# Preparation, attention and projection of the next batch placed inside the feed-forward loop

## The diff under test

- The feed-forward loop of batch b holds the whole front of batch b+1. Its first 12 chunks (PC = 12) take the 32 units of preparation, up to three to a chunk; chunks 12 to 29 take the heads, one a chunk, with the weighing two chunks behind the maxima; chunks 29 to 31 take projection, residual and layer norm. A chunk has 12 slots, after every third matmul, and at each slot a piece of the other batch may stand.
- While a feed-forward runs, its sums and gate and up hold six banks, so the front of batches 1 to 3 has the two banks of ringA alone. Batch 0 uses all eight as before, with no feed-forward beside it.
- gelu: one ScalarE instruction becomes Square (ScalarE), (sq + 1) * gate (VectorE), Tanh (ScalarE), (th + 1) * gate (VectorE).
- All low halves of the exponentials are taken on GpSimd.
- The k and v rows of the last 16 context rows are computed once for all batches, in the setup, and go through DRAM into the bias rows.
- The loops over batches are unrolled.

```diff
+PC = 12
+        STEPS = [range(j * NC // (3 * PC), (j + 1) * NC // (3 * PC)) for j in range(3 * PC)]
@@ tensor
+            def attend(b, t, s):
+                if s == 0 and t in (6, 10, 14):
+                    turn_ctx(b, (t - 6) // 4)
+                if s in (0, 3, 5, 7) and 1 <= t <= H:
+                    score(b, t - 1, (0, 3, 5, 7).index(s))
+                if s in (1, 2, 4, 6) and t < H:
+                    score_max(b, t, (1, 2, 4, 6).index(s))
+                if s == 8 and t < H:
+                    turn_max(b, t)
+                if s == 9 and 2 <= t <= H + 1:
+                    weigh(b, t - 2, 0)
+                if s == 11 and 2 <= t <= H + 1:
+                    weigh(b, t - 2, 1)
...
+            def aside(b, c, s):
+                if b == B:
+                    return
+                if c >= PC:
+                    attend(b, c - PC, s)
+                elif s % 4 == 3:
+                    for p in STEPS[3 * c + s // 4]:
+                        prepare(b, p)
+
+            def gate_up(b, c, m):
...
+                for k in range(KT):
+                    for e, (wl, xl) in enumerate(((0, 0), (0, 1), (1, 0))):
+                        j = pe.matmul(ringB[:, m, :], w[:, wl, m, k, :], xT[:, xl, k, :],
+                                      start=(k == 0 and e == 0), stop=(k == KT - 1 and e == 2))
+                    if k == KT - 1:
+                        j.then_inc(u_full if m else g_full, 1)
+                    aside(b + 1, c, m * KT + k)
...
+            for b in range(B):
+                pe.wait_ge(tl_free, (b + 1) * TT)
+                pe.wait_ge(s_of, 2 * (b + 1) * H)
+                for c in range(NC):
+                    gate_up(b, c, 0)
+                    gate_up(b, c, 1)
+                    if c > 0:
+                        down(b, c - 1, c)
...
+                down(b, NC - 1, None)
@@ scalar
-                    act.activation(gl[:, n, :], ringB[:, 0, :], ACT.Gelu_apprx_tanh,
-                                   scale=dg[:, bass.ds(c, 1)]).then_inc(g_free, 1)
+            def square(i):
...
+                act.activation(gl[:, i % R, :], ringB[:, 0, :], ACT.Square, scale=dsq[:, i % NC:i % NC + 1]).then_inc(s_sqr, 1)
+
+            def tanh(i):
+                act.wait_ge(s_arg, i + 1)
+                act.activation(gl[:, i % R, :], gl[:, i % R, :], ACT.Tanh, scale=dth[:, i % NC:i % NC + 1]).then_inc(s_th, 1)
...
+                        if 1 <= t <= H:
+                            exps(a, t - 1, 0)
+                        square(i)
+                        if 1 <= t <= H:
+                            exps(a, t - 1, 1)
+                        tanh(i)
+                        if 1 <= t <= H:
+                            exps(a, t - 1, 2)
+                        if t < H:
+                            max_row(a, t)
+                        if 1 <= t <= H:
+                            exps(a, t - 1, 3)
...
+                        high(i)
@@ vector
+            def argument(i):
+                dve.wait_ge(s_sqr, i + 1)
+                dve.scalar_tensor_tensor(gl[:, i % R, :], gl[:, i % R, :], 1.0, ringB[:, 0, :],
+                                         ALU.add, ALU.mult).then_inc(s_arg, 1)
+
+            def gated(i):
+                dve.wait_ge(s_th, i + 1)
+                dve.scalar_tensor_tensor(gl[:, i % R, :], gl[:, i % R, :], 1.0, ringB[:, 0, :],
+                                         ALU.add, ALU.mult).then_inc(g_free, 1)
+
+            def inner(i):
...
+                dve.scalar_tensor_tensor(it[:, i % R, :], ringB[:, 1, :], GATED, gl[:, i % R, :],
+                                         ALU.mult, ALU.mult).then_inc(s_it, 1)
```

More of the change, by code:

```diff
@@ L400, in _ @@
-            with sp.Fori(0, B - 1) as b:
-                batch(b, False)
-            batch(B - 1, True)
+            dca_rows(0)
+            next_y(1)
+            for i in range(R):
+                weights(i)
+            dca_rows(1)
+            for b in range(B):
+                for c in range(NC):
+                    if c == 0 and b + 1 < B:
+                        sp.wait_ge(s_l2, (b + 1) * TT)
+                        sp.dma_start(xn[:, :, :], x[b + 1].rearrange("(t p) d -> p t d", p=P)).then_inc(s_xl, 16)
+                        if b > 0:
+                            sp.wait_ge(s_out, 16 * TT * b)
+                        sp.dma_start(xs[:, (b + 1) % 2, :, :],
+                                     x[b + 1].rearrange("(t p) d -> p t d", p=P)).then_inc(s_x, 16)
+                    if c == 20 and b + 2 < B:
+                        next_y(b + 2)
+                        dca_rows(b + 2)
+                    if b * NC + c + R < B * NC:
+                        weights(b * NC + c + R)
+                for i, tt in enumerate(OST):
+                    sp.wait_ge(s_ost, b * TT + i + 1)
+                    sp.dma_start(out[b, tt * P:(tt + 1) * P, :], xs[:, b % 2, tt, :]).then_inc(s_out, 16)
@@ L440, in inverse_root @@
                 pool.tensor_tensor(v, v, mhalf[:, 0:n], ALU.pow).then_inc(s_rstd, 1)
-            pool.sem_inc(s_pl[0], 1)
-            inverse_root(rstd[:, :], TT, 1)
[L445 to L465, removed]
@@ L467, in _, with biased, lows @@
-            with pool.Fori(0, B - 1) as b:
-                batch(b, False)
-            batch(B - 1, True)
+            def biased(b, tt):
+                if tt == 0:
+                    pool.wait_ge(s_x, b * 16 + 16)
+                    pool.wait_ge(s_bo, 1)
+                pool.tensor_tensor(xs[:, b % 2, tt, :], xs[:, b % 2, tt, :], bo_b[:, :], ALU.add).then_inc(s_xb, 1)
+            def lows(b, h, k):
+                pool.wait_ge(sb_free, (b * H + h) * TT + k + 1)
+                pool.tensor_tensor(phl[:, h % R, 1, k, :], pf[:, k, :], phl[:, h % R, 0, k, :],
+                                   ALU.subtract).then_inc(s_pl, 1)
@@ new lines, in low @@
+            def low(b, c):
+                pool.wait_ge(s_ih, b * NC + c + 1)
+                pool.tensor_tensor(ihl[:, c % R, 1, :], it[:, c % R, :], ihl[:, c % R, 0, :], ALU.subtract).then_inc(s_il, 1)
+            inverse_root(rstd[:, :], TT, 1)
+            for tt in range(TT):
+                biased(0, tt)
+            for h in range(H):
+                for k in range(TT):
+                    lows(0, h, k)
+            for tt in range(0, TT, 2):
+                inverse_root(rstd[:, tt:tt + 2], 2, 2 + tt // 2)
@@ new lines, in _ @@
+            for b in range(B):
+                a = b + 1
+                for c in range(NC):
+                    if a < B and 1 <= c - PC <= H:
+                        for k in range(TT):
+                            lows(a, c - PC - 1, k)
+                    low(b, c)
+                    if a < B:
+                        if c == 0:
+                            inverse_root(rstd[:, :], TT, a * NV + 1)
+                        if 6 <= c < 6 + TT:
+                            biased(a, c - 6)
+                        if c >= NC - 2:
+                            tt = 2 * (c - NC + 2)
+                            inverse_root(rstd[:, tt:tt + 2], 2, a * NV + 2 + tt // 2)
@@ L670, in _ @@
-            with act.Fori(0, B - 1) as b:
-                batch(b, False)
-            batch(B - 1, True)
+            max_row(0, 0)
+            for h in range(H):
+                for k in range(TT):
+                    exps(0, h, k)
+                if h + 1 < H:
+                    max_row(0, h + 1)
+                if h == H - 2:
+                    turned_ctx(0, 0)
+                    turned_ctx(0, 1)
+            turned_ctx(0, 2)
+            turned_ctx(0, 3)
+            for tt in range(2):
+                high2(0, tt)
@@ new lines, in _ @@
+            turned2(0, 0)
+            high2(0, 2)
+            turned2(0, 1)
+            high2(0, 3)
+            turned2(0, 2)
+            turned2(0, 3)
+            for b in range(B):
+                a = b + 1
+                for c in range(NC):
+                    i, t = b * NC + c, c - PC
+                    if a == B:
+                        square(i)
+                        tanh(i)
+                        high(i)
+                    elif t < 0:
+                        square(i)
+                        for p in STEPS[3 * c]:
+                            prepare(a, p)
+                        tanh(i)
+                        for p in STEPS[3 * c + 1]:
+                            prepare(a, p)
+                        high(i)
+                        for p in STEPS[3 * c + 2]:
+                            prepare(a, p)
+                    else:
+                        if t in (6, 10, 14):
+                            turned_ctx(a, (t - 6) // 4)
+                        if 1 <= t <= H:
+                            exps(a, t - 1, 0)
+                        square(i)
+                        if 1 <= t <= H:
+                            exps(a, t - 1, 1)
+                        tanh(i)
+                        if 1 <= t <= H:
[4 more added lines that the diff above has]
```

(246 more changed lines are left out.)

673 lines of the change are left out of this document (246 added, 427 removed).

## The program it belongs to

```python
B, S, D, H, HD, F = 4, 512, 512, 16, 32, 4096
q = head_ln(ln(x) @ Wq + bq)
k, v = head_ln(y_main @ Wk + bk), y_main @ Wv + bv
k_dca, v_dca = split(y_dca @ Wkv_dca + bkv_dca)        # y_dca = y[:, -16:]
ctx = attn(q, k, v) + attn(q, head_ln(k_dca), v_dca)
x = x + tanh(g_xattn) * (ctx @ Wo + bo)
gate, up = ln(x) @ Wg.T, ln(x) @ Wu.T
gelu = tanh(0.79788456 * (gate + 0.044715 * gate ** 3)) * gate * 0.5 + gate * 0.5
out = x + tanh(g_ffn) * ((gelu * up) @ Wd.T)
```

## The kernel as it stood

| | before |
|---|---|
| median of 3 runs | 2041.83 us (2038.83 to 2042.93) |
| span of the profiled execution | 2039.8 us (its own time is among the runs above) |
| PE busy | 1719.4 us (84%) |
| DVE busy | 966.6 us (47%) |
| ACT busy | 843.5 us (41%) |
| POOL busy | 326.9 us (16%) |

### One profiled run, no edit

One profiled execution on the slowest core, in us unless ns is written; L12 is line 12 of the kernel. 1 busy time (PEld: TensorE's weight loads), 2 busy tenths in 40 slices (PEclk: granted clock), 3 DMA queues, 4 the chain that ended last, 5 costly groups with the idle time before them and its releaser, 6 DMA issues.

```text
span 2039.8 us, 30597 instructions
## 1 busy us (share of the span) xinstructions
PE 1719.4 (84%) x9560; PEld 879.0 (43%) x9560; DVE 966.6 (47%) x1899; ACT 843.5 (41%) x1296; POOL 326.9 (16%) x290
## 2 busy tenths in 40 slices
PE   1543667789999977889999977799999977799998
PEld 1321334544444434534444434444444445444443
DVE  4999868743452057633451068632541178610101
ACT  3996277622123247522223257431223277422222
POOL 1000013211111123211111123111111123111111
PEclk8555967789999977889999977889999967899999
DMA  7784100012223320022222220022233210023332
GB/s 240 261 271 152 42 1 0 1 47 80 75 93 93 94 89 0 1 62 78 78 92 95 83 84 0 1 78 78 67 104 93 72 68 0 1 88 100 100 108 87
DMA packets 82399, 161.08 MB, mean 79 GB/s; under 512 B 13728, under 2 KB 32672, under 8 KB 82304
## 3 DMA queue, kind: packets, MB, share of 16 engines
q1 hardware_dynamic: 82304, 159.84, 24.5%
HBM read 130.45 MB, written 29.36 MB: 78 GB/s over the span
## 4 chain that ended last, share of the span: by engine, by line
issue 68%; PE 19%; POOL 8%; ACT 2%; DVE 1%; POOLq 1%; DVEq 0%; ACTq 0%; PEldq 0%
PE ringB L908 9%; POOL phl L450 4%; POOL ihl L457 3%; PE ringO L918 2%; PE ringT L918 2%; PE ringO L821 2%; ACT phl L613 1%; PE ringA L755 1%; PE ringA L769 1%; PE ringA L780 1%; ACT pf L612 1%; PE ringB L810 0%; PE ringO L825 0%; DVE pmx L1222 0%; POOL rstd L440 0%
## 5 line engine op out<-in xcount | busy, mean ns | idle before, releaser
L908 PE MATMUL ringB<-xT,wgu 128*128 128x512 f16 x3072 | 693.0, 383 | 3.5 <-ACT xT L640 3.5
L908 PEld LDWEIGHTS ringB<-xT,wgu 128*128 128x128 f16 x3072 | 302.5, 99 | 372.3 <-issue 15.8
L1345 DVE SCALAR_TENSOR_TENSOR it<-ringB,mu,gl 128x512 f32<-128x512 f32 x128 | 96.1, 751 | 764.5 <-PE ringB L908 763.7
L457 POOL TENSOR_TENSOR ihl<-it,ihl 128x512 f16<-128x512 f32 x128 | 159.5, 1246 | 972.9 <-ACT ihl L659 972.9
L655 ACT ACTIVATE gl<-ringB,dg 128x512 f32<-128x512 f32 x128 | 88.0, 687 | 369.5 <-PE ringB L908 369.3
L612 ACT ACTIVATE pf<-ringB,exp_scale 128x512 f32<-128x512 f32 x256 | 179.4, 701 | 122.6 <-PE ringB L810 122.6
L450 POOL TENSOR_TENSOR phl<-pf,phl 128x512 f16<-128x512 f32 x128 | 147.7, 1154 | 439.5 <-ACT phl L613 439.2
L659 ACT ACTIVATE ihl<-it 128x512 f16<-128x512 f32 x128 | 80.6, 630 | 332.4 <-DVE it L1345 332.4
L1222 DVE TENSOR_REDUCE pmx<-ringA 128x32 f32<-128x512 f32 x256 | 164.0, 684 | 74.7 <-PE ringA L780 73.2
L918 PE MATMUL ringO<-wdn,ihl 128*128 128x512 f16 x768 | 186.6, 379 | 0.3 <-POOL ihl L457 0.3
L918 PE MATMUL ringT<-wdn,ihl 128*128 128x512 f16 x768 | 186.6, 379 | 0.0
(11 more groups left out here) (195 smaller groups left out, 1782.3 us busy)
## 6 DMA issues: line engine op xcount, KB each, us to landing
wgu<-wscratch SPq DMA_DIRECT2D x128, 512.0 KB, 4.0
wdn<-wscratch SPq DMA_DIRECT2D x128, 256.0 KB, 2.7
wscratch<-xnT SPq DMA_DIRECT2D x32, 512.0 KB, 2.9
wscratch<-xnT SPq DMA_DIRECT2D x32, 256.0 KB, 2.2
phl<-L_ffn_gate_W_packed_dram SPq DMA_DIRECT2D x32, 128.0 KB, 2.7
phl<-n_L_ffn_up_W_packed_dram SPq DMA_DIRECT2D x32, 128.0 KB, 2.8
xn<-in_x_dram SPq DMA_DIRECT2D x4, 1024.0 KB, 5.2
x_sb<-in_x_dram SPq DMA_DIRECT2D x4, 1024.0 KB, 5.4
```

The costliest lines, as they stand in the source:

```text
L457: pool.tensor_tensor(ihl[:, n, 1, :], it[:, n, :], ihl[:, n, 0, :], ALU.subtract).then_inc(s_il, 1)
L908: i = pe.matmul(ringB[:, m, :], w[:, wl, m, k, :], xT[:, xl, k, :], start=(k == 0 and e == 0), stop=(k == KT - 1 and e == 2))
L1345: dve.scalar_tensor_tensor(it[:, n, :], ringB[:, 1, :], mu[:, bass.ds(c, 1)], gl[:, n, :], ALU.mult, ALU.mult).then_inc(s_it, 1)
```

## On the chip

Change in run time: -5.5%.

The kernel after the change takes 1928.56 us (median of four runs, 1928.05 to 1929.29); the kernel before, on the same chip, 2040.33 us. The ratio is 0.9452 (95% interval 0.9438 to 0.9465): 112 us faster, where 76 us were forecast. The profiled execution has a span of 1927.5 us.

The account below looks back on a forecast made before the run. The matmul engine's work was taken as the bound: 290 us feed-forward and preparation, 88 heads, 12 projection and transposes, 390 us a batch. Losses of 16, 10 and 8 gave 424 against 450, and the kernel 1965 us, range 1895 to 2045.

Parts of the forecast that it names:

- A weighing matmul takes 0.08 us at full clock, a head 5.5 us: Heads in the loop: 40 weighing matmuls at 0.08 us, 3.2 us; with scores and maxima 5.5 us, 88 for 16 heads.
- One microsecond of stall a head: Chunks with a head: scores on one bank wait for two exponentials of 0.70 us, about 1 us a chunk, 16 us.
- Feed-forward and preparation keep 290 us: Feed-forward loop of a batch: the matmul engine's work on feed-forward and preparation stays at 290 us.
- Preparation in twelve chunks loses 10 us: Chunks with preparation: 2.7 units a chunk, chained over three engines, lose some 10 us.
- Projection, transposes and border 20 us: End of each batch's front: projection and transposes add 12 us, layer norm at the batch border loses 8 us.
- the longer chain fits behind up and down: Gelu chain of some 3.3 us fits in 5.4 us of up and down matmuls; the last feed-forward stays as it is.
- The other side: Loop: stalls of 3 us a chunk lower the clock; batch 465 us, kernel about 2090 us; chance of slower 0.16.

## Review

### Why the prediction was right, and where its sizes were off

**The main cause.** Putting the heads between the feed-forward matmuls hides one in the waits of the other: a chunk with a head and 36 feed-forward matmuls takes 13.0 us. The 36 matmuls alone take 7.8 us, and the same head alone on the same two PSUM banks took 13.1 us at half clock. With dummy matmuls in its waits it took 11.75 us at full clock, or at least 7.8 us if all their time is taken off (an estimate), so one behind the other the two would take 15.6 us or more. With heads, projection and layer norm moved behind the loop and nothing else changed the kernel took 2359 us (one run) against 1929 us. Against the kernel before, whose heads had eight banks and took about 7.4 us each, a batch falls from 450.5 to 411.9 us, and the other two by as much.

**The clock is a part of it, and not the whole.** Dummy matmuls in the attention stages of the kernel before raised the granted clock from 0.75 to 1.00 there and gave 46.6 us in all four batches, 10 to 14 us a batch. The gain of the change was about 38.4 us in each of three batches. The rest, some 27 us a batch, has more than one source. The dummies may hide a little of what the clock is worth, but VectorE was busy 92% beside them, so a head of 6.7 us could lose at most another 0.5 us, 9 us a batch (an estimate). The new heads are faster without any overlap too: those of batch 0 took 7.1 us less in all, with their low halves on GpSimd and not on VectorE. And 3.8 us of matmuls a batch are gone, since the last context rows are computed once. What is left is the overlap with a full clock, matmuls that run while the heads wait. No run takes these shares apart, and the clock's share was measured in the arrangement of before.

**The sum, term by term.** The prediction was 424 us a batch; measured were 412. The sum came this close in part by luck, since its errors have both signs: the heads with their stalls came out 21 us below it and feed-forward with the preparation's matmuls 7 us, while the preparation's losses came out 4 to 6 us and the border with the transposes 11 us above it.
- *"A weighing matmul takes 0.08 us at full clock, a head 5.5 us."* This step failed in size. It took the mean of a stretch at mixed clock, 0.09 us, and scaled it down by a little. The timeline shows two values and no mean: 0.043 us at the upper level, 0.082 us at the lower. Forty of them are 1.8 us and not 3.2, 23 us a batch.
- *One microsecond of stall a head.* Right: 200 us with 15 heads leave PE idle 12.5 us, 0.8 us each. With both terms a head adds 5.2 us, where 6.5 us were forecast.
- *Feed-forward and preparation keep 290 us.* Somewhat less, 283 us: chunks are 7.8 us and not 8.0, 250 us, and the preparation added 37 us before. The matmuls for the last context rows, 3.8 us a batch in the trace of before, are gone.
- *Preparation in twelve chunks loses 10 us.* Too little: preparation adds 50 us instead of 37, with 3.8 us of matmuls fewer among it, so some 16 us are lost. (The last of its twelve chunks already shares time with the first head; with the heads behind the loop the twelve added 47 us, which makes it 14.) The longest chunk, 23.0 us, holds a wait of TensorE of 4.2 us for VectorE, which does thirteen small instructions of the head norms' roots, 3.6 us, before it frees the one bank of projections. Behind the wait eight float32 matmuls took 5.98 us instead of 3.60, at a granted clock of 0.61.
- *Projection, transposes and border 20 us.* Too little: the last three chunks add 26 us and the three context transposes inside the heads 1.7 us each, 31 us.

**Gelu.** The forecast held that the longer chain fits behind up and down; it does, with 0.8 us in the last feed-forward. It did not count what square and tanh save: with gelu as one instruction again the kernel took 1983 us, because ScalarE then loads a table twice in each chunk with a head, 1.28 us a load, and such a chunk takes 14.4 us instead of 13.0. So the new gelu is worth 54 us of the 112 us, as a condition of the overlap; where exponentials and gelu never meet, in the last feed-forward, it gains nothing.

**The other side.** The prediction's way to a slower kernel was stalls of 3 us a chunk and a clock that falls by them. It did not come about: between 600 and 800 us the clock was 1.00, with 0.8 us of idle time a chunk. With the heads alone behind the loop the clock did fall, to 0.50 in a stretch of 100 us.

### What to carry to other kernels

Where two stages of a kernel wait for different engines and belong to different batches, one in-order stream that alternates small pieces of both can take much less than the two one behind the other (here 13.0 us instead of 15.6 or more), even if one of them must get by with a quarter of the PSUM banks. Before such a forecast, read matmul times from a timeline at one clock level, not from a mean over a stretch with a mixed clock. And look at what the merged stream makes neighbours on every engine: here two functions of ScalarE from different tables would have cost half of the gain.

### What the runs showed of the hardware that was not expected

- 97-column matmuls, each with a weight load of 128 columns of its own, follow each other in 0.043 us at the upper clock level, in which no time of the weight loads' own is seen. The 128-column dummies came at 0.055 us each (12 of them span 0.83 us, 6 span 0.50 us).
- Matmuls that compute nothing can pay: 1570 more of them took 46.6 us off the kernel before. The identity times itself, placed in the waits, was enough for a granted clock of 1.00 between 760 and 820 us.
- Heads alone on two banks, with TensorE waiting for ScalarE at about every second score and for VectorE at as many maxima, were granted 0.50 for the whole of a 100 us stretch.
- With tanh moved ahead of the preparation's units on ScalarE and VectorE, in twelve chunks a batch, the kernel took 15.7 us longer. What the traces show beside it looks harmless: VectorE stands idle for tanh for 4.7 us instead of 2.7 in the first five chunks, at most 0.8 us at a time.
- An instruction of VectorE (128x256, float32) that took 0.42 us with GpSimd idle took 1.4 us beside GpSimd's low halves, twelve times of thirteen in batch 0. So in batch 0 the 1.2 us a head that VectorE handed to GpSimd came back to it in good part.
